# Eight-core recurrent layer with feed-forward gate: later Alpha matmuls for chunk 0, W_B in larger loads, bias of the first Bx added at its move

## The diff under test

Five things are done. Alpha's matmuls of chunk 0 move from step 78 to step 80, behind the transposes of the fourth tile. W_B is laid out in pairs of row blocks: three loads of 1 MB and two of 512 KB take the place of eight loads of 512 KB, and the casts wait for the pair. A, b_B (by partition) and the mask come in one load instead of two. The first Bx (steps 0 to 127) gets its bias when it is moved from PSUM, instead of by eight matmuls. GpSimd makes the three bf16 parts of b_B's row (`thirds`) at step 10, behind the scaling of tile 1, instead of before step 0, and TensorE waits for them at `B0_STEP`. ScalarE's eight fills of A are spread between its casts of W_B.

```diff
+AL_STEP[0] = LN_LAST[3] + 2
+BB_STEP = LN_STEP[1, 9] + 1
...
-    wbt = nc.dram_tensor("wbt", [D, D], F32, kind="ExternalInput").ap()
+    wbt = nc.dram_tensor("wbt", [DC // 2, 128, 2 * D], F32, kind="ExternalInput").ap()
...
-            for dc in range(DC):
-                sync.dma_start(out=wbf[dc], in_=wbt[128 * dc:128 * (dc + 1), :]).then_inc(s_wb[dc], 16)
+            for c in range(3):
+                sync.dma_start(out=raw[c], in_=wbt[c, :, :]).then_inc(s_wb[2 * c], 16)
+            sync.dma_start(out=wbf[6], in_=wbt[3, :, 0:D]).then_inc(s_wb[6], 16)
+            sync.dma_start(out=wbf[7], in_=wbt[3, :, D:2 * D]).then_inc(s_wb[7], 16)
...
-            gpsimd.dma_start(out=mk_sb, in_=mk_d).then_inc(s_c[1], 16)
...
-            gpsimd.wait_ge(s_c[2], 16)
-            gpsimd.wait_ge(s_mr, 2)
-            gpsimd.wait_ge(s_pool, 8)
-            thirds(bB_hi, bB_sb, s_bB, 0, 0)
             for t in range(T):
+                if t == BB_STEP:
+                    gpsimd.wait_ge(s_c[2], 16)
+                    gpsimd.wait_ge(s_mr, 2)
+                    gpsimd.wait_ge(s_pool, 8)
+                    thirds(bB_hi, bB_sb, s_bB, 0, 0)
...
-                i = vector.tensor_copy(out=d1r[:, 0:128, ec, 1], in_=bx0_ps[0][ec])
+                i = vector.tensor_scalar(out=d1r[:, 0:128, ec, 1], in0=bx0_ps[0][ec], scalar1=bc_sb[:, ec:ec + 1],
+                                         scalar2=None, op0=ALU.add)
...
-            for c in range(DC):
-                scalar.activation(out=d1r[:, :, c, 0], in_=a_sb[:, c:c + 1].to_broadcast([128, RING]),
-                                  func=AF.Copy).then_inc(s_aev, 1)
             for dc in range(1, DC, 2):
+                for c in ((0, 1, 2, 3), (4, 5), (6, 7), ())[dc // 2]:
+                    scalar.activation(out=d1r[:, :, c, 0], in_=a_sb[:, c:c + 1].to_broadcast([128, RING]),
+                                      func=AF.Copy).then_inc(s_aev, 1)
                 h0 = 512 if dc == 7 else 0
                 i = scalar.activation(out=wb_sb[:, D * dc + h0:D * (dc + 1)], in_=wbf[dc][:, h0:D], func=AF.Copy)
-                i._wait_ge(s_wb[dc], 16)
+                i._wait_ge(s_wb[dc if dc == 7 else dc - 1], 16)
...
-                i = scalar.activation(out=d1r[:, 0:128, ec, 1], in_=bx0_ps[0][ec], func=AF.Copy)
+                i = scalar.activation(out=d1r[:, 0:128, ec, 1], in_=bx0_ps[0][ec], func=AF.Identity,
+                                      bias=bc_sb[:, ec:ec + 1])
...
-                if dc == 5:
-                    tensor.wait_ge(s_bB, 4)
-                    for ec in range(DC):
-                        tensor.matmul(out=bx0_ps[0][ec], lhsT=bB_hi[0:3, 128 * ec:128 * (ec + 1)],
-                                      rhs=ones[0:3, 0:128], start=False, stop=False, skip_group_check=True)
...
                     tensor.wait_ge(s_eq, 2 * NE)
+                    tensor.wait_ge(s_bB, 4)
                     for ec in range(DC):
                         tensor.matmul(out=bx0_ps[1][ec], lhsT=bB_hi[0:3, 128 * ec:128 * (ec + 1)],
```

More of the change, by code:

```diff
@@ L197 @@
 AL_STEP = {_c: ABS_STEP[2 * _c + 1] + 24 for _c in range(HC)}
+AL_STEP[0] = LN_LAST[3] + 2
+assert ABS_STEP[1] + 24 <= AL_STEP[0] < bx_step(1, 0)
+BB_STEP = LN_STEP[1, 9] + 1
 ALV_STEPS = place(DVE_FREE, AL_STEP[HC - 1] + 20, 10)
@@ L388, in build_nc @@
     b2_d = nc.dram_tensor("b2", [3, D], F32, kind="ExternalInput").ap()
-    a_d = nc.dram_tensor("afull", [128, DC], F32, kind="ExternalInput").ap()
-    mk_d = nc.dram_tensor("mask", [128, 1], F32, kind="ExternalInput").ap()
+    a_d = nc.dram_tensor("afull", [128, 2 * DC + 1], F32, kind="ExternalInput").ap()
     y_out = nc.dram_tensor("y", [HALF, D], F32, kind="ExternalOutput").ap()
@@ L412, in build_nc @@
         d1s = d1.rearrange("p (j t) -> p t j", t=RING)
-        a_sb = sb("a_sb", DC)
-        mk_sb = sb("mk_sb", 1)
+        abm_sb = sb("abm_sb", 2 * DC + 1)
+        a_sb = abm_sb[:, 0:DC]
+        bc_sb = abm_sb[:, DC:2 * DC]
+        mk_sb = abm_sb[:, 2 * DC:2 * DC + 1]
         am_sb = sb("am_sb", DC)
@@ L946, in _ @@
                 if dc == 2:
-                    vector.wait_ge(s_c[1], 16)
                     i = vector.tensor_scalar(out=am_sb, in0=a_sb, scalar1=mk_sb, scalar2=None, op0=ALU.mult)
@@ L1068, in _ @@
         def _(scalar):
-            scalar.dma_start(out=a_sb, in_=a_d).then_inc(s_c[0], 16)
+            scalar.dma_start(out=abm_sb, in_=a_d).then_inc(s_c[0], 16)
             scalar.dma_start(out=bB_sb[0:3, :], in_=bB_d).then_inc(s_c[2], 16)
             scalar.wait_ge(s_c[0], 16)
-            for c in range(DC):
-                scalar.activation(out=d1r[:, :, c, 0], in_=a_sb[:, c:c + 1].to_broadcast([128, RING]),
-                                  func=AF.Copy).then_inc(s_aev, 1)
             for dc in range(1, DC, 2):
+                for c in ((0, 1, 2, 3), (4, 5), (6, 7), ())[dc // 2]:
+                    scalar.activation(out=d1r[:, :, c, 0], in_=a_sb[:, c:c + 1].to_broadcast([128, RING]),
+                                      func=AF.Copy).then_inc(s_aev, 1)
                 h0 = 512 if dc == 7 else 0
                 i = scalar.activation(out=wb_sb[:, D * dc + h0:D * (dc + 1)], in_=wbf[dc][:, h0:D], func=AF.Copy)
-                i._wait_ge(s_wb[dc], 16)
+                i._wait_ge(s_wb[dc if dc == 7 else dc - 1], 16)
                 i.then_inc(s_wcvA, 1)
             for ec in range(4):
-                i = scalar.activation(out=d1r[:, 0:128, ec, 1], in_=bx0_ps[0][ec], func=AF.Copy)
+                i = scalar.activation(out=d1r[:, 0:128, ec, 1], in_=bx0_ps[0][ec], func=AF.Identity,
+                                      bias=bc_sb[:, ec:ec + 1])
                 if ec == 0:
@@ L1394 @@
     shared = {
-        "wbt": cm(W_B.T), "wct": cm(W_C.T), "w12": w12,
+        "wbt": cm(W_B.T.reshape(DC // 2, 2, 128, D).transpose(0, 2, 1, 3)).reshape(DC // 2, 128, 2 * D),
+        "wct": cm(W_C.T), "w12": w12,
         "bB": cm(np.broadcast_to(b_B, (3, D))), "bC": cm(np.broadcast_to(b_C, (3, D))),
         "b1": cm(b1.reshape(HC, 128).T), "b2": cm(np.broadcast_to(b2, (3, D))),
-        "afull": cm(A.reshape(DC, 128).T),
     }
@@ L1404 @@
         m["xm"] = cm(x[c // 2, HALF * (c % 2):HALF * (c % 2 + 1)])
-        m["mask"] = np.full((128, 1), float(c % 2), np.float32)
+        m["afull"] = np.concatenate([A.reshape(DC, 128).T, b_B.reshape(DC, 128).T,
+                                     np.full((128, 1), float(c % 2), np.float32)], axis=1)
         in_maps.append(m)
```

## The computation

```python
xn = layernorm(x)                          # x: (4, 8192, 1024)
Bx = einsum('bld,ed->ble', xn, W_B) + b_B
h  = tanh(A * h + Bx[:, t])                # 8192 steps in order
s  = einsum('lbd,ed->lbe', hs, W_C) + b_C
# binarized weights: alpha * sign(w), alpha = mean(|w|, axis=1)
g  = silu(gelu(xn @ bin(w1).T + b1) @ bin(w2).T + b2)     # H = 4096
return x + s * g
```

## The kernel as it stood

| what | value |
|---|---|
| device time, median of 3 runs | 3350.19 us (3334.03, 3350.19, 3351.91) |
| profiled execution: span of the slowest core | 3333.1 us |
| spans of the 8 cores | 3322.7 to 3333.1 us |
| VectorE busy | 3087.7 us, 93% |
| ScalarE busy | 3040.7 us, 91% |
| TensorE busy | 2237.6 us, 67% |
| GpSimd busy | 1200.3 us, 36% |
| chain that ended last | VectorE 57%, ScalarE 38%, TensorE 3%, issue 2% |

### One profiled run, no edit

The page is one execution under the profiler, slowest core; times in us unless marked ns, Lnnn a source line. Parts: engine busy times, 40 slices in busy tenths (PEclk is TensorE's granted clock), DMA queues, the critical chain, the costliest instruction groups (busy, mean ns, idle before and its releaser), DMA issues.

```text
span 3333.1 us, 99044 instructions; the slowest of 8 cores (3322.7 to 3333.1 us)
## 1 busy us (share of the span) xinstructions
PE 2237.6 (67%) x13033; PEld 1377.9 (41%) x13033; DVE 3087.7 (93%) x32627; ACT 3040.7 (91%) x32878; POOL 1200.3 (36%) x1660
## 2 busy tenths in 40 slices
PE   5667745666666667777667777777777767677642
PEld 3444423444444444444444444444444444444421
DVE  7888899999999999999999999999999999999987
ACT  6999989999999999999988888888888888888876
POOL 5655645766665666566301111101111011011110
PEclk7766555777777876777878878878888888887775
DMA  5555423454444444444445454444444445444421
GB/s 169 175 158 172 134 66 81 130 148 143 131 135 146 137 138 136 138 151 144 136 123 160 134 156 134 154 145 142 150 155 137 153 138 161 135 139 145 128 87 48
DMA packets 229272, 457.42 MB, mean 137 GB/s; under 512 B 23542, under 2 KB 56566, under 8 KB 224511
## 3 DMA queue, kind: packets, MB, share of 16 engines
q1 hardware_dynamic: 227244, 448.96, 44.1%
q0 software_dynamic: 1216, 2.11, 0.4%
q10 hardware_dynamic: 150, 0.02, 0.0%
HBM read 394.35 MB, written 58.74 MB: 136 GB/s over the span
## 4 chain that ended last, share of the span: by engine, by line
DVE 57%; ACT 38%; PE 3%; issue 2%; DMA 0%; POOL 0%; DVEq 0%; ACTq 0%; POOLq 0%
DVE pk L981 23%; ACT pk L1109 22%; DVE pk L993 20%; DVE pk L1005 7%; ACT pk L1094 5%; ACT stage L1115 3%; ACT d L1141 3%; ACT thb L1164 2%; ACT h_odd L1158 2%; DVE zb L923 2%; DVE raw L912 2%; ACT raw L1158 1%; DVE hsT L904 1%; ACT stage L1158 1%; DVE xsT L891 1%
## 5 line engine op out<-in xcount | busy, mean ns | idle before, releaser
L993 DVE TENSOR_TENSOR_SCAN pk<-pk,d 128x6 f32<-128x6 f32 (+1 forms) x15456 | 1624.3, 166 | 202.7 <-ACT pk L1109 2.7
L1109 ACT ACTIVATE pk<-pk 128x3 f32<-128x3 f32 (+1 forms) x15453 | 1520.3, 157 | 232.9 <-DVE pk L993 8.8
L1311 PE MATMUL pk<-xfT,w1r 128*128 128x256 bf16 x4096 | 671.9, 319 | 751.3 <-ACT h_odd L1158 376.7
L981 DVE TENSOR_TENSOR_SCAN pk<-pk,d 128x4 f32<-128x4 f32 x12160 | 1147.6, 163 | 16.7 <-ACT pk L1089 0.4
L1094 ACT ACTIVATE pk<-pk 128x2 f32<-128x2 f32 x12156 | 1104.9, 157 | 31.2 <-DVE pk L981 1.7
L1311 PEld LDWEIGHTS pk<-xfT,w1r 128*128 128x128 bf16 x4096 | 429.4, 111 | 942.2 <-issue 847.3
L1005 DVE TENSOR_TENSOR pk<-pk,al 128x64 f32<-128x64 f32 (+2 forms) x2512 | 519.5, 207 | 1.2 <-PE pk L1318 1.2
L837 POOL TENSOR_SCALAR thb<-thb 128x512 f32<-128x512 f32 x64 | 95.5, 1492 | 962.5 <-ACT thb L1164 962.5
L845 POOL TENSOR_TENSOR raw<-raw 128x512 f32<-128x512 f32 x62 | 78.3, 1262 | 766.6 <-DVE raw L912 766.6
L1277 PE MATMUL pk<-xsT,wb_sb 128*128 128x256 bf16 x1984 | 346.8, 334 | 0.0
L1344 PE MATMUL pk<-w2r,h_odd 128*128 128x256 bf16 x2048 | 306.2, 303 | 9.4 <-DMA w2r<-s_d 9.3
(11 more groups left out here) (118 smaller groups left out, 2610.0 us busy)
## 6 DMA issues: line engine op xcount, KB each, us to landing
w1r<-s_d SPq DMA_DIRECT2D x512, 256.0 KB, 3.0
w2r<-s_d SPq DMA_DIRECT2D x512, 256.0 KB, 3.4
raw<-w SPq DMA_DIRECT2D x32, 1024.0 KB, 6.6
xq<-xp SPq DMA_DIRECT2D x32, 512.0 KB, 5.1
s_d<-stage SPq DMA_DIRECT2D x64, 256.0 KB, 3.5
xq<-xm SPq DMA_DIRECT2D x32, 512.0 KB, 4.7
q_d<-qb SPq DMA_DIRECT2D x64, 256.0 KB, 3.5
raw<-xm SPq DMA_DIRECT2D x32, 512.0 KB, 4.5
```

The source lines that it names most:

```text
L981: i = vector.tensor_tensor_scan(out=um_ps(v, t % 8), data0=hm_ps(v, t % 8), data1=d1s[:, sl, 2 * c0:2 * (c0 + n)], initial=0.0, op0=ALU.mu ...
L993: i = vector.tensor_tensor_scan(out=u_ps(w, bk, t % 8), data0=h_in, data1=d1s[:, sl, 2 * c0:2 * (c0 + n)], initial=0.0, op0=ALU.mult, op1= ...
L1109: i = scalar.activation(out=h_out, in_=pairs(u_ps(w, bk, t % 8)), func=AF.Tanh)
L1311: i = tensor.matmul(out=f1_ps[g % 2], lhsT=w1r[g % 3][:, 128 * dc:128 * (dc + 1)], rhs=xfT[i_ % 2][:, 256 * dc:256 * (dc + 1)], start=(dc ...
```

## A guess before measuring

The recurrence's steps, 0.40 us each, set the end, so only step 0's start and stalls count. -5.5 + 0.5 + 1.5 - 0.55 - 1 = -5 us from 3350.19: about 3345 us, range 3328 to 3352.

## On the chip

The kernel needs nearly the same time, 0.17% less.

Twelve runs of each kernel on the chip of the result: 3344.91 us after against 3350.56 us before (medians; ratio 0.9983, 95% interval 0.9975 to 0.9991). That is 5.7 us less, within 2.5 and 0.9 thousandths of the time. The three first runs of before had a median of 3350.19 us.

The account below looks back on a forecast made before the run.

Parts of the forecast that it names:

- The stall of VectorE goes, 5.5 us: At the fourth tile (step 89), VectorE's 5.63 us idle behind alpha's matmuls of chunk 0 goes with transposes first: -5.5 us.
- Half a microsecond given back at the second part of Bx for steps 256 on: After the stall, TensorE has little idle time up to the next alpha chunks and this Bx; late once: +0.5 us.
- b_B's rows come 2 us late and cost 1.5 us: Rows ready at 44.5 us, wanted at 42.53; TensorE's queue slides 2.0 us, tile 2's transposes end late: +1.5 us.
- the way to a slower kernel that the prediction named, 3.3 us a pair: GpSimd's pairs all take 3.3 us beside VectorE, TensorE slides 6 us, W_B lands 2 us later: about +2 us, 3352 us.
- The bias matmuls go, 0.55 us: Before step 0, eight bias matmuls right ahead of TensorE's last sixteen go: -0.55 us.
- W_B's last piece lands about 1 us earlier: Before step 0, both engines wait for its landing at 21.4 us; fewer issues may bring it forward: about -1 us, an estimate.

## Review

### Why the prediction was right, and where its sum was not

The main cause of the 5.7 us: the fourth tile's transposes stood in TensorE's queue behind alpha's matmuls of chunk 0, which waited 6.8 us for ScalarE's moves of the Bx of steps 128 to 255 and then held TensorE for 6.7 us, while the step at which VectorE had to copy that tile stood still. Moving the matmuls behind the transposes alone took the kernel from 3336.36 to 3330.36 us (ratio 0.9982, interval 0.9973 to 0.9991); all the rest of the change without that move measured 3337.57 us beside the same 3336.36 (1.0004, 0.9995 to 1.0013).

The forecast was 3345 us, 0.15% less; measured 3344.91 us, 0.17% less. Point by point:

- **The stall of VectorE goes, 5.5 us.** Right. Steps 89 to 96 went from 8.7 to 2.8 us, 5.9 us less by the medians of the cores; the 5.63 us read from one core was near the small end (8.3 to 9.2 us for those steps). What made the time come all the way through is that the kernel is one chain of 8192 steps: a step that starts earlier stays earlier, and with the alpha matmuls moved alone the steps 0 to 256 took 102.9 us, 5.9 less than before: no wait came back.
- **Half a microsecond given back at the second part of Bx for steps 256 on.** Wrong. Steps 96 to 256 took 64.2 to 64.3 us by median in every one of the kernels. TensorE had no 3.2 us of idle time there any more, but its work ended in time. In the profile after, those Bx matmuls take 1.05 to 1.09 us for eight at 66 us, where they took 1.89 us at 70 us before; with the alpha matmuls moved alone the first eight took 1.89 us again, and there too no step waited.
- **b_B's rows come 2 us late and cost 1.5 us.** Right in mechanism, a little too large: steps 57 to 89 took 14.0 us by median after 12.8, so 1.2 us, and with the rows (b_B's three bf16 parts) made before step 0 again they took 12.8 us. On the four cores where TensorE stayed at 1.2 GHz until all this was over (1, 2, 4, 5) they cost 1.6 us, on the four where its clock rose 0.2 to 0.7. The rows took 8.9 us and not 9.3, as a pair of GpSimd's operations took 2.27 us beside the steps; the way to a slower kernel that the prediction named, 3.3 us a pair, did not come about. It had been seen only beside VectorE's casts of W_B. TensorE began 1.7 us late against the steps (19.3 us after the start of step 0 instead of 17.6), not 2.0. On the core that was the slowest of the profile, steps 57 to 89 took 13.0 us, since TensorE's clock rose in the middle of the second part of Bx. The windows view shows it, for core 0 and then for core 1:

```profile
42.00:45.00 3.00, 2.96 (x24) 2.25 (x25) 2.40 (x24) 2.79 (x29) 2.81 (x6) 0.50 0.02 5
45.00:50.00 5.00, 4.33 (x54) 3.21 (x53) 4.68 (x47) 4.91 (x51) 4.73 (x4) 0.94 0.18 52
```

```profile
45.00:50.00 5.00, 5.00 (x39) 3.63 (x39) 4.10 (x41) 4.20 (x43) 4.54 (x9) 0.50 0.18 56
```

  The columns are the window, its length, the busy time and count of TensorE, weight loads, VectorE, ScalarE and GpSimd, then TensorE's granted clock, the share of the DMA engines and GB/s. Core 0 was granted 0.50 (1.2 GHz) up to 45 us and 0.94 in the next 5 us, nearly all at 2.4 GHz; core 1 was still at 0.50 there, and its steps waited.
- **The bias matmuls go, 0.55 us.** About half of it. The eight matmuls are gone, but the bias is now added in the moves out of PSUM, and the prediction put that at nothing: the four moves take 1.13 us against 0.88 on VectorE and 1.14 against 0.79 on ScalarE, and step 0 starts 1.47 us after the last matmul where it started 1.23 us after. That takes 0.24 us back and leaves about 0.3. No run changed the bias alone. The start of step 0 as a whole came 1.1 us earlier by medians and 0.7 by means.
- **W_B's last piece lands about 1 us earlier.** This step failed. Its cast starts at 20.4 us before and 20.5 us after, and the means over three kernels with eight loads and three with five are both 20.7 us. That both engines wait for it was taken as the whole bound of that stretch; TensorE, whose matmuls end it, was behind on its own as well: in the kernel before (core 5) its first matmul waited for the first cast at 16.19 us, and 48 matmuls in one piece held it until 22.16. The change did remove that delay (first cast 12.4 us instead of 15.3, medians), and TensorE then stood idle for the last piece instead: its last matmul ends 1.3 us after the start of the last cast, where it ended 2.3 us after (medians). Of this 1.0 us the bias matmuls can explain 0.55 at most; that TensorE is no longer behind was in no term of the prediction. Why the scalings of the first tile fell from 4.9 to 2.1 us is shown by the kernel with b_B's rows made before step 0 again, which has 4.9 us again: GpSimd's operations at the same time hold VectorE up. The Trainium skill, "SBUF — State Buffer", section "SBUF: two separate sides", says that VectorE and GpSimd share a port pair: a VectorE operation in a mode that uses two ports, or a GpSimd operation, whichever starts first, holds it for the whole instruction while the other is blocked. The trace agrees: with the rows made before step 0, each long gap between the transposes that follow the scalings falls on an addition of GpSimd of 1.25 us. TensorE and GpSimd of that kernel (core 5):

```profile
12.13 0.80 PE L1186 MATMUL pk<-ident,xnq 128*128 128x128 bf16 x3 [1.05 <-DVE xnq L876]
...
14.53 0.55 PE L1186 MATMUL pk<-ident,xnq 128*128 128x128 bf16 x2 [1.05 <-DVE xnq L876]
```

```profile
10.73 1.25 POOL L702 TENSOR_TENSOR bB_sb<-bB_sb,thb 3x512 f32<-3x512 f32 x1
...
13.14 1.25 POOL L702 TENSOR_TENSOR bB_sb<-bB_sb,thb 3x512 f32<-3x512 f32 x1
```

So the size is in part luck. The prediction had -1.55 us before step 0, where the traces show -0.7 to -1.1, and -3.5 us in the steps, where they show -4.9. Errors of opposite sign hid each other, above all the gain from a landing that came no earlier and the half microsecond for a Bx that was not late, and the sum of -5 us stood beside -5.7 measured. The main term, the stall of VectorE, was right in mechanism and nearly in size. The absolute time came out because the time before was that of the same chip; on the chip of the experiments the kernel before took 3336.36 us, 14 us less, which is more than twice the effect.

The Trainium skill, "DMA: Bandwidth & Descriptors", section "Measured (HBM→SBUF, 128 partitions, SWDGE, issued from GpSimd)", advises to batch transfers to 1 MiB or more. An arrival that is earlier by that rule is not shown here. What the traces do show is that the DMA engines are a little busier early on. The windows view from 3 to 9 us, for core 0 before and then after (the last two figures are the busy share of the DMA engines and GB/s):

```profile
3.00:9.00 6.00, 0.45 (x2) 0.21 (x2) 4.16 (x17) 3.91 (x7) 2.57 (x6) 1.00 0.88 252
```

```profile
3.00:9.00 6.00, 0.88 (x4) 0.42 (x4) 4.32 (x19) 3.47 (x5) 0.94 (x3) 1.00 1.00 263
```

Over the eight cores the share in these 6 us is 0.86 before and 0.94 after (means), which is worth about half a microsecond of transfers (an estimate, 0.08 of 6 us). From 9 to 20 us it is 0.98 to 1.02 on every core of both kernels: the engines are full whatever the size of the loads. The last landing shows nothing of that half microsecond, and what took it stays open.

With W_B cast earlier, the loads of the other weights also start earlier (13.2 us instead of 16.6, medians) and might have taken it. The kernel with the rows made before step 0 speaks against that: it has the larger loads of W_B, its other weights start at 16.6 us again, and its last cast of W_B starts at 20.7 us, no earlier than the 20.4 before.

### What to carry to other kernels

Where one engine's in-order queue feeds a chain, look for a long piece that waits for something late and stands ahead of a short piece that the chain needs; here swapping the two cost nothing that could be measured and gave the whole stall. The bound of a stretch is the engine that ends it: when it waits for data at the end, look whether it was behind by itself up to there, since removing one of the two delays shows only the other. Work that is moved out of one engine's instructions into another's is not gone: look what the other's instruction then takes. An effect of 0.1% is better read by counting the steps of the chain in every core's trace than from the end time of one run.

### What the runs showed of the hardware

- GpSimd operations on only three partitions held up VectorE operations on 128: eight scalings of 128 columns took 4.91 us beside them and 2.14 us without. The other way round, a pair of these GpSimd operations took 3.3 us beside VectorE's casts of W_B and 2.27 us beside the steps.
- The scans, the statistics and the copies from PSUM in the steps took no longer beside the same GpSimd operations: steps 0 to 57 took 23.0 us with the rows made beside them, and 23.0 to 23.1 us without.
- Cores of one run that execute the same program got different clocks in the same stretch: from 45 to 50 us of the kernel after, core 0 was granted 0.94 of full speed, core 6 0.77, and cores 1, 2, 4, 5 and 7 0.50.
- Of two cores that load the same x, one got its first tile about 2 us before the other, in every pair and in all six profiled kernels (4.5 to 5.4 us on the one, 6.5 to 8.3 us on the other); which of the two it is changed from kernel to kernel.
- Moves of 128x128 f32 from PSUM that also add a bias per partition took longer: four took 1.13 us against 0.88 on VectorE (`tensor_scalar` in place of `tensor_copy`) and 1.14 us against 0.79 on ScalarE (Identity with a bias in place of Copy).
